# Attention heads sorted by transfers and scaled with inverses read back through DRAM, with a new order of the work

### What does this kernel compute?

```python
attn = softmax(logits)                                    # 16 heads, 512 x 512 each
out = jnp.einsum('bhqk,bhkd->bhqd', attn, v)              # 8 channels a head
out = jnp.transpose(out, (0, 2, 1, 3)).reshape(B, T, D)
return jnp.einsum('btd,de->bte', out, w_out) + b_out
```

```python
# layer 0: x = x + attention_0(xn) + block(xn)
#   block: a = attention_1(ln(xn)) @ Wo + bo + xn
#          h2 = ln(a); top 2 of 8 experts by h2 @ Wr
#          return sum of gated experts(h2) + a          (128 -> 512 -> 128, gelu)
# layer 1: x = x + attention_2(xn) + experts(xn)        (top 2 of 8, 128 -> 128 -> 128, gelu)
```

### Which lines change?

1. The steps of H become seven for each attention: two sorts (transfers that put the sums of the exponentials and the raw values of a pair of quads into buffers with one row for each channel), a reciprocal on VectorE, a write of the 16 x 512 inverses to DRAM, a read of them that gives each of a head's 8 channels a copy, one multiplication on VectorE, and the output product. The three turns of each attention on TensorE are gone. In the values' weights the columns are interleaved (value, ones, value, zero, ...), so that a matmul has 32 columns where it had 25.
2. For each sequence a list of attentions tells whether attention 1 comes before attention 0 (it does for sequences 1, 2 and 3). There the experts start from attention 1 alone, and attention 0 is added into the accumulator later.
3. Some waits of VectorE on its own last instruction become waits on the last writer of the tile.
4. The order string is another one.

```diff
-SUM_COL, ODD_ROW = HD, 16
-ODD_COL = SUM_COL + 1 + ODD_ROW
-V_COLS, PAIR_COLS = ODD_COL, ODD_COL + SUM_COL + 1
+VALUE_ROWS, SUM_COL = 2 * HD, 1
+V_COLS, PAIR_COLS = 2 * VALUE_ROWS, 3 * VALUE_ROWS
...
-ATTENTIONS = ((0, 0), (0, 1), (1, 0), (1, 1), (0, 2), (2, 0), (2, 1), (1, 2), (3, 0), (3, 1), (2, 2), (3, 2))
+ATTENTIONS = ((0, 0), (0, 1), (1, 1), (1, 0), (0, 2), (2, 1), (2, 0), (1, 2), (3, 1), (3, 0), (2, 2), (3, 2))
+def last_of(b):
+    return 0 if ATTENTIONS.index((b, 1)) < ATTENTIONS.index((b, 0)) else 1
...
-        heads += [("heads_turn", b, u, pair) for pair in range(QUADS // 2)] + [("heads_back", b, u), ("out_project", b, u)]
+        heads += [("heads_sort", b, u, 0), ("heads_sort", b, u, 1), ("heads_inverse", b, u), ("heads_write", b, u),
+                  ("heads_read", b, u), ("heads_norm", b, u), ("out_project", b, u)]
...
 SCORE = """
...
-4VS0T6M2S4H6S0M2S4VM0M2S4VM0S4VM2S4F6H0S4M2VT6S0M4S2H6M0S4VS2M4S0H6M2S4VM0S4M2GVS0M4VS2M0G6S4M2S0VGT6M4S2GI0I4M2M0VS
-4M2J6S0S4VM2M0J6S4S2VJ0S4S2T6J1J6S4S2VS0S4J6VS2S0S4J6G2VS0S4S2VVVVH6H2G3H6J2H6G
...
+M0S2S4VT6S0M4S2VM0S4M2VHM0S4VHT6S2M4S0F6S2M4S0HVS2M4S0J6M2S4HVS0HM4VS2M0S4VM2S0M4VS2M0T6VS4M2S0J6M4S2VS0M2VS4M0M2HJ6S
+4VS0S2H4T5J6S0S2S4GVVS0S2G6S4S0GGVVHS2S4S0J6J2S4VVVHI0J6HHI4G6J0J6J1J0HHJ6G1H0G
 """
...
# VectorE
-                elif kind == "heads_turn":
...
-                    eng.reciprocal(inv_sum[:, :, :], src[:, :, :, SUM_COL]).then_inc(vector_done.sem, 1)
...
-                    eng.tensor_tensor(dst, src[:, :, :, 0:HD], inv, ALU.mult).then_inc(vector_done.sem, 1)
...
-                elif kind == "heads_back":
-                    eng.tensor_copy(headsT[:, :], bank(step)).then_inc(vector_done.sem, 1)
...
+                elif kind == "heads_inverse":
+                    n_heads = ATTENTIONS.index(step[1:])
+                    for pair in range(QUADS // 2):
+                        eng.wait_ge(heads_landed[pair].sem, 32 * (n_heads + 1))
+                    eng.reciprocal(heads_den[:, :], heads_den[:, :]).then_inc(vector_done.sem, 1)
+                    order.dve[step] = vector_done.count()
+                elif kind == "heads_norm":
+                    eng.wait_ge(inverses_read.sem, 16 * (ATTENTIONS.index(step[1:]) + 1))
+                    eng.tensor_tensor(headsT[:, :], heads_raw[:, :], heads_inv[:, :], ALU.mult)\
+                       .then_inc(vector_done.sem, 1)
...
 # VectorE, expert_out and alike
-                    eng.wait_ge(vector_done.sem, vector_done.n)
+                    after_writer(f"acc{b % 2}", f"gate{layer}")
...
# ScalarE, before the copy into head_sums
-                        eng.wait_ge(work_full.sem, order.work["heads_turn", *order.head_pairs[q - 2]] + 1)
+                        eng.wait_ge(heads_landed[q % 2].sem, 32 * (q // 2))
...
# TensorE
-                elif kind == "heads_turn":
...
-                    for t in range(TILES):
-                        ins = eng.transpose(dst[:, t * P:(t + 1) * P], head_sums[:, q % 2, t * P:(t + 1) * P],
-                                            ident[:, :])
...
-                elif kind == "heads_back":
...
-                        ins = eng.transpose(dst[:, t * P:(t + 1) * P], heads[:, t, :], ident[:, :])
...
# SyncE
+                elif kind == "heads_sort":
+                    u, pair = step[2:]
+                    q = order.head_pairs.index((b, u, pair))
+                    if q >= 2:
+                        eng.wait_ge(vector_done.sem, order.dve["heads_norm", *ATTENTIONS[q // 2 - 1]])
+                    eng.wait_ge(scalar_done.sem, order.act["values", b, u, 2 * pair + 1, TILES - 1])
+                    rows_of = slice(HALF * pair, HALF * pair + HALF)
+                    for dst, src in ((heads_den, head_sums[SUM_COL:P:VALUE_ROWS, q % 2, :]),
+                                     (heads_raw, head_sums[0:P:2, q % 2, :])):
+                        eng.dma_start(dst[rows_of, :], src).then_inc(heads_landed[pair].sem, 16)
+                        heads_landed[pair].count()
+                elif kind == "heads_write":
+                    eng.wait_ge(vector_done.sem, order.dve["heads_inverse", *step[1:]])
+                    eng.dma_start(inverses, heads_den[:, :]).then_inc(inverses_written.sem, 16)
+                    inverses_written.count()
+                elif kind == "heads_read":
+                    eng.wait_ge(inverses_written.sem, 16 * (ATTENTIONS.index(step[1:]) + 1))
+                    eng.dma_start(heads_inv[:, :], inverses.unsqueeze(1).to_broadcast([HEADS, HD, TILES * P]))\
+                       .then_inc(inverses_read.sem, 16)
+                    inverses_read.count()
```

More of the change, by code:

```diff
@@ L60, in chains @@
         front += [("project", b, 1, 2), ("bias", b, 0), ("bias", b, 1)] + ([("clear_v", b, 2)] if b == 0 else [])
+        if last_of(b) == 0:
+            n = front.index(("turn", b, "x"))
+            own = front[n:]
+            first = [step for step in own if step[2:] in (("h",), (1,)) or step[2] == 1 and len(step) > 3]
+            front = front[:n] + [step for step in first if step[0] != "bias"] + [step for step in own if step not in first] + \
+                [step for step in first if step[0] == "bias"]
         ffn += [("stats", b, "a"), ("norm", b, "a"), ("turn", b, "a"), ("route", b, 0), ("gate_exp", b, 0),
@@ new lines @@
+S4AM0VM2AM4S0S2M0AM4S2M0VM4S2S0T6S2VAVS4HM0M2VM4S0AT6S2ALVS4VS0VM2LM4AVS0S2VS4M0M2A6S4VVM0S2T4A6HS2M0VM4S2A6AM0S2S4V
+S2VAM4S0M2KM4AS0KVT6M2M0S4VM2S4M0S4S2HKVLM4M0HS2VT6S4M2VM0M4S2VM0S2VM4S2M0S4HVHS2M0S4T6VM2M0S4VM2S4H6M0S4M2VS0M4HVVM
+2HT6A0S4LM2A6S0S4HVS2HHM0A6S4S2A0AAAA1T6VS4M2S0VKHKVS4M2S0H6FS4M0FVS2S4VVVKS2M0S4VF6M2S4M0VE4F6AM2M0FM4VVE2FE0O6T0M4
+M2HAM0OE4E2E0O6M4M2M0OE4O6T4AM2M0M4OE2E0E4T6E2E0O6S4AS2M0OF4E0O6S2AM4S0OE2M4M0O6S4M2AM0OO2E4E0OT6O3OF6S4S0VFM2AFS4S0
+VVVM2S4S0HVF6M4S0S2VHVS0M4S2F6A0S4S2G1HF6S4FVGM2S0S4HVVHKVGVFM0S2I4I2H6FF4KT5A6S0S2S4FVHKA0AFI2I4F6M0M2VVVS4S0F6FJ2S
@@ new lines @@
+4S0J6M4AS2VVS0M2AM4G6E0A2A6M4KM0M2VVFA6E4A0KE2J1E4AT6F0J2O6M0M4S2OM0S2E4M2M0O6M2M4M0AOE2E4O6S0M2M4OE0S2M4F6T0J1E4KM2
+M0O6AM2M4M0OE2HA0J6S4S2AM0VVM4S0M2O6S4M0M2VM4AS0OS2M0S4HVAHVS2M4E0T6E2E4AAE0E2E4M0M2O6T2M0M4M2OS0VM4S2HAS0O6M4M2S0VM
+4M0S2VM4M2S0OS4S0M2VHS4M2S0H6S4M2VS0M4S2O6T2T3S0M4M2OM0S4S2FVVS4M0S2VS4S0KFVS2KM4VS0KS4M2VS0M2S4J6T0F1S2VM4S2S0F6HVS
+4M2M0VVS4M2F6S0HS4M2VS0T6M4S2VS0HM4S2VM0VM2S4M0VS2HM4M0S2T6VM4FHM2S0J6S4M0S2VVM4S2VS0HKT6M2FFM4KKS0H6S2M0VM4S2G6S0M2
+S4VM0GT6S2M4VM0I2AM4VM0S2HA6HVS4M0S2A6S4M0I2T6M4VVM0S2VM4S0G6S2M0S4HVVVS2S0M4A6S2GVHHS4M0S2VT6M4S0M2F6S4S0VVM2S4VHM0
@@ L173, in __init__ @@
         self.max_quads = [step[1:] for step in plan if step[0] == "max_turn"]
-        self.head_pairs = [step[1:] for step in plan if step[0] == "heads_turn"]
+        self.head_pairs = [step[1:] for step in plan if step[0] == "heads_sort"]
         self.projects = [step[1:] for step in plan if step[0] == "parts"]
@@ L276, in build @@
         head_sums = sb("head_sums", [P, 2, TILES * P])
-        heads = sb("heads", [P, TILES, P])
-        inv_sum = sb("inv_sum", [P, TILES, 2 * QH])
+        heads_raw = sb("heads_raw", [P, TILES * P])
+        heads_den = sb("heads_den", [P, HALF])
+        heads_inv = sb("heads_inv", [P, TILES * P])
+        inverses = nc.dram_tensor("inverses", [HEADS, TILES * P], F32).ap()
         headsT = sb("headsT", [P, TILES * P])
@@ L340, in build @@
         thirds_landed = [signal(f"thirds_landed{slot}", 16) for slot in range(STACK_SLOTS)]
+        inverses_written = signal("inverses_written", 16)
+        inverses_read = signal("inverses_read", 16)
+        heads_landed = [signal("heads_landed0", 16), signal("heads_landed1", 16)]
         max_landed = [signal("max_landed0", 16), signal("max_landed1", 16)]
@@ L385, in bank, with after_writer @@
                 return one_bank(step)
+            written = {}
+            def after_writer(*names):
+                at = max(written.get(name, 0) for name in names)
+                if at:
+                    eng.wait_ge(vector_done.sem, at)
             for step in order.plan:
@@ L391, in _ @@
                     eng.wait_ge(vector_done.sem, vector_done.count())
-                    eng.memset(v_ones[0][:, :, :, SUM_COL::ODD_COL], 1.0).then_inc(vector_done.sem, 1)
-                    order.dve[step] = vector_done.count()
+                    for odd in range(2):
+                        eng.memset(v_ones[0][:, :, :, V_COLS * odd + SUM_COL:V_COLS * odd + SUM_COL + 1], 1.0)\
+                           .then_inc(vector_done.sem, 1)
+                        order.dve[step] = vector_done.count()
                 elif kind == "stats":
@@ L411, in _ @@
                        .then_inc(vector_done.sem, 1)
-                    order.dve[step] = vector_done.count()
+                    order.dve[step] = written[f"var_eps{n_set}"] = vector_done.count()
                 elif kind == "norm":
@@ L425, in _ @@
                         n = vector_done.count()
-                    order.dve[step] = n
+                    order.dve[step] = written["normed_" + what] = n
```

(43 more changed lines are left out.)

57 lines of the change are left out of this document (20 added, 37 removed).

### What did one profiled run look like?

One profiled execution on the slowest core, in us unless ns is written; L12 is line 12 of the kernel. 1 busy time (PEld: TensorE's weight loads), 2 busy tenths in 40 slices (PEclk: granted clock), 3 DMA queues, 4 the chain that ended last, 5 costly groups with the idle time before them and its releaser, 6 DMA issues.

```text
span 771.6 us, 16158 instructions
## 1 busy us (share of the span) xinstructions
PE 735.7 (95%) x6366; PEld 401.4 (52%) x6366; DVE 586.9 (76%) x1162; ACT 499.5 (65%) x623; POOL 184.5 (24%) x425
## 2 busy tenths in 40 slices
PE   5789999999999999999999999999999999999998
PEld 2433545776435465556544446566544566743344
DVE  5999995376999786468898887664888643589984
ACT  6177664547787656655778764746687683377784
POOL 5255451022441003013541100020652000010000
PEclk8699999999999999999999999999999999999999
DMA  5334530000302000030310110030030000021000
GB/s 156 85 95 142 174 94 3 17 3 5 89 6 55 24 16 3 25 85 3 82 31 3 51 43 3 4 91 4 17 95 5 1 1 3 1 64 31 17 5 14
DMA packets 34907, 31.70 MB, mean 41 GB/s; under 512 B 10280, under 2 KB 33200, under 8 KB 34608
## 3 DMA queue, kind: packets, MB, share of 16 engines
q1 hardware_dynamic: 33488, 29.09, 13.9%
q10 hardware_dynamic: 1152, 1.05, 0.5%
q0 software_dynamic: 192, 0.52, 0.3%
HBM read 7.32 MB, written 1.05 MB: 11 GB/s over the span
## 4 chain that ended last, share of the span: by engine, by line
PE 75%; DVE 11%; ACT 11%; issue 2%; POOL 1%; DMA 0%; ACTq 0%; DVEq 0%; POOLq 0%
PE psum L969 18%; PE psum L891 14%; PE psum L956 14%; PE psum L870 8%; PE psum L843 8%; DVE neg_max L507 6%; ACT probs L768 4%; PE psum L820 3%; ACT probs L744 3%; ACT L768 2%; ACT L744 2%; PE psum L823 2%; PE psum L918 1%; PE psum L848 1%; PE psum L903 1%
## 5 line engine op out<-in xcount | busy, mean ns | idle before, releaser
L507 DVE TENSOR_REDUCE neg_max<-psum 128x2 f32<-128x1024 f32 (+2 forms) x320 | 345.1, 1112 | 79.1 <-PE psum L848 52.0
L744 ACT ACTIVATE probs<-psum 128x1024 f32<-128x1024 f32 (+1 forms) x320 | 288.4, 938 | 113.8 <-PE psum L870 112.5
L891 PE MATMUL psum<-probs,v_ones 128*25 128x512 f32 (+3 forms) x1536 | 151.6, 492 | 0.1
L768 ACT ACTIVATE probs<-psum,col 128x512 f32<-128x512 f32 x160 | 98.7, 688 | 52.9 <-PE psum L956 52.5
L969 PE MATMUL psum<-ew,probs 128*128 128x128 f32 x1024 | 128.6, 279 | 0.0
L969 PEld LDWEIGHTS psum<-ew,probs 128*128 128x128 f32 x1024 | 120.3, 192 | 15.8 <-issue 13.5
L843 PE MATMUL psum<-k_stack,q_stack 64*128 64x512 bf16 (+3 forms) x768 | 115.3, 332 | 11.4 <-ACT probs L744 4.3
L956 PE MATMUL psum<-normed_T_a,ew 128*128 128x512 f32 x256 | 117.3, 597 | 0.0
L1054 POOL TENSOR_SCALAR_AFFINE_SELECT probs<-probs 128x512 f32<-128x512 f32 x128 | 81.2, 643 | 139.7 <-ACT probs L744 138.1
L870 PE MATMUL psum<-q_stack,k_stack 64*128 64x512 bf16 (+3 forms) x768 | 107.8, 327 | 6.4 <-ACT probs L744 3.3
L668 DVE SCALAR_TENSOR_TENSOR acc<-psum,gate,acc 128x128 f32<-128x128 f32 x256 | 72.0, 344 | 36.5 <-PE psum L969 32.5
(11 more groups left out here) (131 smaller groups left out, 580.4 us busy)
## 6 DMA issues: line engine op xcount, KB each, us to landing
q_stack<-part SPq DMA_DIRECT2D x66, 128.0 KB, 2.4
k_stack<-part SPq DMA_DIRECT2D x66, 128.0 KB, 2.5
ew<-w_expert_in SPq DMA_DIRECT2D x4, 512.0 KB, 4.6
ew<-w_expert_out SPq DMA_DIRECT2D x4, 512.0 KB, 5.2
q_stack<-k_stack SPq DMA_DIRECT2D x14, 128.0 KB, 2.3
q_stack<-maxT SPq DMA_DIRECT2D x48, 32.0 KB, 1.9
x_in<-x SPq DMA_DIRECT2D x4, 256.0 KB, 3.0
out<-acc SPq DMA_DIRECT2D x4, 256.0 KB, 2.6
```

The costliest lines, as they stand in the source:

```text
L507: eng.tensor_reduce(neg_max[:, q % 2, :, xs[0]:xs[-1] + 1, i], src, AX_X, ALU.max, negate=True).then_inc(vector_done.sem, 1)
L744: eng.activation(dst, src, ACT.Exp, scale=SCALE).then_inc(probs_ready.sem, 1)
L768: ins = eng.activation(probs[:, order.slot[step[:-1]], 2 * k + f, :], two_banks(step)[:, f, :], ACT.Gelu_apprx_tanh if layer else ACT.Gelu ...
L891: ins = eng.matmul(sum_bank[32 * c:32 * c + V_COLS, q0:TILES * P], v_ones[u][:, j, g // 2 * QH + c, col0:col0 + V_COLS], probs[:, order.sl ...
```

### How fast was the old version?

| | |
|---|---|
| time, median of 3 runs | 775.28 us (771.7 to 775.81) |
| profiled execution: its own time, its span | 773.3 us, 771.6 us |
| TensorE matmul (PE) busy | 735.7 us (95%) |
| VectorE (DVE) busy | 586.9 us (76%) |
| ScalarE (ACT) busy | 499.5 us (65%) |
| GpSimd (POOL) busy | 184.5 us (24%) |
| chain that ended last | PE 75%, DVE 11%, ACT 11%, DMA 0% |
| 0 to 40 us of the span | PE busy 26.2 us, DVE 29.5 us |
| 40 to 120 us | PE 76.2 us, DVE 77.9 us |
| 120 to 740 us | PE 605.6 us, DVE 460.8 us |
| 740 to 772 us | PE 27.7 us, DVE 18.4 us |

### What was expected?

The prediction took TensorE to bound the kernel, with VectorE holding as much only in the first 40 us and the stretch up to 120 us. It summed 775.3 - 22.9 + 3 + 2 = 757.4 us, range 749 to 768 us.

### Did it help?

Run time went down by 1.5%.

| | before | after |
|---|---|---|
| time, median | 775.54 us (4 runs, 771.7 to 775.94) | 762.71 us (4 runs, 761.48 to 766.98) |
| ratio | | 0.9854, 95% interval 0.9826 to 0.9882 |
| profiled execution: its time, its span | 773.3, 771.6 us | 761.48, 759.6 us |

The kernel is faster by 1.5%: 12.8 us by the medians, 11.3 us by the ratio (9 to 13.5 us). L535 is VectorE's row maxima, L557 its multiplication of the heads, L567, L677 and L690 its additions into the accumulator; L770 and L794 are ScalarE's exponentials of the scores and its gelu of the experts. PEld is TensorE's loading of weights.

What follows compares the result with a forecast made beforehand.

Steps and rivals of the forecast that it cites:

- The turns are 22.9 us, and nearly all of it lies where TensorE sets the pace: Head turns and turns back in all twelve attentions: removing their 22.9 us of TensorE busy time was subtracted in full.
- VectorE does 15 us less, mostly off the path: Heads' work on VectorE: loses 27.0 us, gets back multiplications and reciprocals, net 15 us less, mostly off the path.
- The new order only shifts work: Kernel's end: the new order puts more layer-1 expert work there, shifted and not added, leaving a loss of 2 to 4 us.
- 3 us for the tail and 2 us at new seams: Added losses: tail grows from 5.86 to 10.5 to 11 us, partly filled by expert work; idle time at new seams.
- Inside the kernel other attentions fill the latency: Three successive transfers per attention, each at least 1.9 us: other attentions' work covers them, except at the end.
- SyncE's waits could hold back the maxima, for 782 us: Before second scores: SyncE's in-order waits delay the maxima, 12 times 2.5 us, about 782 us; chance of slower 0.04.

### Why was the prediction right in its direction, and wrong in its sum?

The forecast was 757 us with a range of 749 to 768 us; the kernel takes 762.7 us, so the range held. Of the forecast gain of 18.3 us there came 12.8 us by the medians.

The main cause. The change takes the three turns of each attention off TensorE and about half of the heads' work off VectorE, and hides the transfers that replace them by an order that gives them time. In that order the turns' TensorE work is worth nearly the whole gain: with 144 turns that nobody needs put back into the kernel after, the time was that of the kernel before again (772.8 us, ratio 0.998, spread; 775.9 us, ratio 1.002, in rows of twelve). In the old order the same work is worth less. All of it removed, VectorE's part too, with nothing in its place, made the kernel 6.0 us faster (ratio 0.9922). The same work gone in the new order, with transfers but without the round trip of the inverses, made it 12.2 us faster (0.9842); with the round trip it is 11.3 us (0.9854, or 12.8 us by the medians). So about half of the gain comes from the removed work in either order, and the other half only with the new order. Neither the transfers nor the new order gained alone, as far as tried: the transfers put into the old order made the kernel 9.3% slower (845.2 us), and the new order with turns 1.8% slower (787.9 us). In both the places of the steps were found by a simple rule, so a better placing could be faster.

- "The turns are 22.9 us, and nearly all of it lies where TensorE sets the pace": this step failed, twice. First the size. The rows of the groups count matmuls to their ends, while the next has begun. 144 turns added to the new kernel as 36 groups of four had 22.7 us in their row, and TensorE was busy only 12.7 us more; the time rose by 9.8 us, and by 13.2 us with the turns in rows of twelve. Perfetto Trace Analysis of the Trainium skill, in Identifying the Most-Contended Engine, says that matmul busy share is not a good measure of how close a kernel is to roofline, because pipelined instructions look smaller in the trace. It prices no group of matmuls, and here the row of a group looked larger than what it cost: 22.7 us listed, 12.7 us of busy time, 9.8 us of time.
- Then the pace of that same step. Being busy for 95% of the span didn't make TensorE the only bound. With 108 turns cut from the old order, the time changed by a ratio of 0.9987 (0.9963 to 1.0011): TensorE was busy 8.6 us less and idled 6.8 us more, and VectorE's share of the chain that ended last went from 11% to 19%. The same section of Perfetto Trace Analysis in the Trainium skill says to optimise the most-contended engine first, and for TensorE to judge headroom by MFU (the share of its peak arithmetic) and the busy share of its weight loads. That share was 52% in the kernel before, where VectorE was busy for 76%, so the rule doesn't clearly name TensorE here; no run relieved VectorE alone to test it.
- "VectorE does 15 us less, mostly off the path": it was put at nothing in the sum, and that is likely too low. By its rows the heads' work fell by 12.2 us (27.0 to 14.8, as the twelve reciprocals took 6.6 us and not 4); VectorE as a whole was busy 16.9 us less. In the old order, taking VectorE's part of the turns away too (586.9 to 570.5 us busy), and the other 36 turns with their banks, brought the gain from 1.0 to 6.0 us. How much of these 5 us is VectorE's, the turns' or the banks' wasn't separated.
- "The new order only shifts work": the order was put at nothing but a loss at its seams, and it is worth 6.2 us (give or take 2.8) with the removed work gone. What of it is the order, the list of attentions that lets the experts start from attention 1, or the looser waits of VectorE, wasn't tried.
- "3 us for the tail and 2 us at new seams": TensorE's idle time grew by 7.1 us, of which 4.2 us lie between 45 and 120 us and only 0.7 us in the last window, because the order filled the tail with expert work: from the last product with the values to the last addition it took 13.8 us (5.9 before), TensorE busy for 11.9 of it. The idle time was not the transfers' doing: it was there too without the round trip (8.5 us between 45 and 120 us, against 7.0). And the idle time is no price by itself: with the 144 turns put back as added work the new kernel is as fast as the old one, though it idles 5 to 8 us more, because it is also busy 6 us less with as many matmuls.
- "Inside the kernel other attentions fill the latency": right, but only by the new order. There the output product stands 8 to 110 steps of TensorE (scores, values and experts counted) behind the last product with the values; in the old order half of them stood 1 to 16 behind. TensorE's wait for the scaled heads was 1.3 us in the new order and 51.4 us with the transfers in the old one.
- "SyncE's waits could hold back the maxima, for 782 us": this didn't happen. SyncE waited 37.5 us for the reciprocals and 12.1 us for the writes to land, but TensorE only 1.2 us for the maxima. Where the kernel became slow (transfers in the old order), it was through VectorE standing in front of the multiplication.

The turns were priced too high, and VectorE's relief and the new order at nothing. The errors cancelled in part; that the range held was luck to that extent. In the terms of the trace, TensorE's busy time fell by 19.1 us where 22.9 us were taken, and its idle time grew by 7.1 us where 5 us were added.

### What carries over to other kernels?

Price work that is to leave TensorE by what the whole engine's busy time would lose, not by its group's row: here 0.09 us a turn where the row said 0.16. That loss can be measured by adding the same work where nobody needs it. Before counting even that as time, ask which engine takes over when TensorE gets faster: in an order that is tuned for its durations, taking work from one engine may give nothing until the others are relieved and the steps are placed anew. A chain of transfers costs almost nothing if the list of steps leaves room for it, and tens of microseconds if an in-order engine meets its end too early; so count the steps between producer and consumer first.

### What did the runs show of the hardware?

- Four turns of 128 columns in float32 last 0.60 to 0.66 us from the first start to the modelled end of the last, twelve in a row 1.47 to 1.53 us: about 0.11 us for each further turn in a row, and 0.09 us of the engine's busy time when they are added to a packed stream.
- The reciprocal is dear for its size: 0.36 us for 32 columns out of PSUM, 0.55 us for 64 columns in SBUF, where the multiplication of 512 columns took 0.69 us. The twelve made 6.6 us, where about 4 had been estimated.
- A write of 32 KB to DRAM landed in 1.5 us and a read of 256 KB, eight copies of each row, in 3.2 us. DMA: Bandwidth & Descriptors of the Trainium skill, in Anatomy of one DMA — SWDGE (gpsimd) path, puts the fixed cost of a transfer near 2 us, mostly the receipt of the write, and says that a DRAM target is the heaviest; that path isn't the one used here, where SyncE's queue took these transfers, and here the write to DRAM, 1.5 us, was quicker than the transfer of the maxima inside the core, 1.8 us.
- Stationary tiles of 32 instead of 25 columns, with values 8 bytes apart, cost nothing that shows: the matmul of 512 columns took 604 ns against 600, its weight load 108 ns against 102 (mostly hidden), and VectorE's copy of the values 417 ns against 416.
- TensorE's granted clock averaged 0.947 of full speed (2.4 GHz) in the old order with transfers, against 0.986 in the kernel before. In a wait of 13.06 us, which ended at 130.84 us, it went from full speed (1.00 from 116 to 120 us) to the lower level of 1.2 GHz (0.50 from 124 to 132 us), and averaged 0.75 in the 4 us behind, when TensorE was busy again.
